# Linear attention layer on one core: the keys' feature map in float32 on four row groups, with the key-value product beside it by token tile

## The diff under test

The keys (`kT`) are kept in float32 instead of as two float32r parts; VectorE no longer makes the low part. The feature map takes one head at a time, with 32 rows of contraction and 64 columns, head `k` of each block of four into the bank `k`, for one token tile; the weight `fmap_k` holds the map four times, once for each 32 rows. VectorE empties two banks with one instruction. The key-value product of the sequence before is cut by token tile and stands, with the context's transposes, in front of the map of each tile. The order for one sequence becomes keys; for each tile product part, transposes, map; then attention; then values. The query map stands directly behind the query projection. On VectorE the context's low parts and the map's evictions come first, then the block-diagonal copy, the attention's output and the values' evictions. The wait for the transposes' banks at a group's start names the job that used the bank. The groups of the loop are written out as straight code.

```diff
-            kT = (sb("kT_hi", [P, KC, SK], F32R), sb("kT_lo", [P, KC, SK], F32R))
+            kT = sb("kT", [P, KC, SK])
...
+            m_banks = mem.enter_context(nc.psum_tensor("m_banks", [P, 4, 512], F32))
+            bank += [m_banks[:, i, :] for i in range(4)]
...
-                M_RING += [("kt", r, c) for c in range(KC)] + [("v", r, j) for j in range(NT)]
+                M_RING += [("kt", r, c) for c in range(KC)] + [("kmap", r, i) for i in range(HPC * NT)]
+                M_RING += [None] + [("v", r, j) for j in range(NT)]
                 M_RING += [("qt", 0, c) for c in range(KC)] if r == 0 else []
-                M_RING += [("kmap", r, i) for i in range(2 * NT)]
                 M_RING += [("qmap", 0, p) for p in range(NP)] if r == 0 else []
...
 # VectorE, one sequence
-                            for c in range(KC):
-                                dve.wait_ge(kt_hi, b * KC + c + 1)
-                                nc.vector.scalar_tensor_tensor(kT[1][:, c, :], m_bank(("kt", r, c))[:, 0:SK], bias_col[:, 1, c:c + 1],
-                                                               kT[0][:, c, :].bitcast(F32), ALU.add, ALU.subtract
-                                                               ).then_inc(kt_lo, 1)
...
+                            for j, (t0, n) in enumerate(TT):
+                                if not (mode == "last" and r == GB - 1):
+                                    lo_ctx(g, mode, r + 1, j)
+                                dve.wait_ge(kmap_mm, b * NT + j + 1)
+                                for half in range(2):
+                                    nc.vector.tensor_scalar(
+                                        kmap[0:n, j, half * 512:(half + 1) * 512].rearrange("p (k f) -> p k f", k=2),
+                                        m_banks[0:n, 2 * half:2 * half + 2, 0:KC * FD], 0.0, mask_cur[0:n, r % 2, j:j + 1],
+                                        ALU.max, ALU.mult).then_inc(kmap_ok, 1)
+                            if not (first and r == 0):
+                                kv_blocks(b - 1)
                             if mode != "sum":
                                 ternary(g, mode, r)
+                            if not (first and r == 0):
+                                attn_out(g, r)
...
 # TensorE
-                    def mapped_keys(g, r, i):
-
-                        j, half = divmod(i, 2)
+                    def mapped_keys(g, r, j):
+
                         t0, n = TT[j]
-                        dst = m_take(g, ("kmap", r, i))
-                        for cc in range(2):
-                            last = split_matmul(dst[0:n, cc * F4:(cc + 1) * F4],
-                                                [(cut(kT, slice(None), 2 * half + cc, slice(t0, t0 + n)), cut(bdk, slice(None)))])
+                        dst = [m_take(g, ("kmap", r, j * HPC + k)) for k in range(HPC)]
+                        for c in range(KC):
+                            for k in range(HPC):
+                                rows = slice(k * HD, (k + 1) * HD)
+                                last = nc.tensor.matmul(dst[k][0:n, c * FD:(c + 1) * FD], kT[rows, c, t0:t0 + n], fmap_k[rows, :],
+                                                        start=True, stop=True)
                         last.then_inc(kmap_mm, 1)
...
+                            for j in range(NT):
+                                if not (first and r == 0):
+                                    kv_part(b - 1, j)
+                                if not (mode == "last" and r == GB - 1):
+                                    transpose_ctx(g, mode, r + 1, j)
+                                if j == 0:
+                                    pe.wait_ge(kt_ok, (b + 1) * KC)
+                                mapped_keys(g, r, j)
...
                             else:
-                                kv(b - 1)
+                                attend(b - 1, (r - 1) % GB)
...
-                            pe.wait_ge(kt_lo, (b + 1) * KC)
-                            for i in range(2 * NT):
-                                mapped_keys(g, r, i)
-                            if r == 1:
-                                pe.wait_ge(qmap_ok, (g + 1) * NP)
-                            if not (first and r == 0):
-                                attend(b - 1, (r - 1) % GB)
```

More of the change, by code:

```diff
@@ L109, in flamingo_gated_layer, with map_block @@
                 wT[w] = (sb(f"w{w}T_hi", [P, KC, H], F32R), sb(f"w{w}T_lo", [P, KC, H], F32R))
-            bdk = (sb("bdk_hi", [P, F4], F32R), sb("bdk_lo", [P, F4], F32R))
+            fmap_k = sb("fmap_k", [P, FD])
             bdq = (sb("bdq_hi", [P, 2 * FD], F32R), sb("bdq_lo", [P, 2, 2 * FD], F32R))
-            def map_block(w, part, h):
+            def map_block(part, h):
                 rows, cols = slice(h * HD, (h + 1) * HD), slice(h % 2 * FD, (h % 2 + 1) * FD)
-                if w == "k":
-                    return bdk[part][rows, h * FD:(h + 1) * FD]
                 return bdq[1][rows, h // 2, cols] if part else bdq[0][rows, cols]
@@ L149, in flamingo_gated_layer @@
             abs_sum = sb("abs_sum", [P, NCH])
-            bank = [mem.enter_context(nc.psum_tensor(f"bank{i}", [P, 512], F32)) for i in range(8)]
+            bank = [mem.enter_context(nc.psum_tensor(f"bank{i}", [P, 512], F32)) for i in range(2)]
+            m_banks = mem.enter_context(nc.psum_tensor("m_banks", [P, 4, 512], F32))
+            bank += [m_banks[:, i, :] for i in range(4)]
+            bank += [mem.enter_context(nc.psum_tensor(f"bank{i}", [P, 512], F32)) for i in range(6, 8)]
             T_BANKS, M_BANKS = (0, 1), (2, 3, 4, 5)
@@ L169, in flamingo_gated_layer @@
             wsum_mm, w_t = sem("wsum_mm"), sem("w_t")
-            ctx_hi, x_hi, kt_hi, qt_hi, qmap_ok, kvbd_top = (sem(n) for n in (
-                "ctx_hi", "x_hi", "kt_hi", "qt_hi", "qmap_ok", "kvbd_top"))
+            ctx_hi, x_hi, kt_ok, qt_hi, qmap_ok, kvbd_top = (sem(n) for n in (
+                "ctx_hi", "x_hi", "kt_ok", "qt_hi", "qmap_ok", "kvbd_top"))
             den_ok, asum_ok, ternb_ok, w_ok, tanh_ok = (sem(n) for n in ("den_ok", "asum_ok", "ternb_ok", "w_ok", "tanh_ok"))
-            ctx_lo, x_lo, kt_lo, qt_lo, v_ok, kmap_ok, kvbd_bot, attn_ok, ln_step, xhat_ok, recip_ok = (
-                sem(n) for n in ("ctx_lo", "x_lo", "kt_lo", "qt_lo", "v_ok", "kmap_ok", "kvbd_bot",
+            ctx_lo, x_lo, qt_lo, v_ok, kmap_ok, kvbd_bot, attn_ok, ln_step, xhat_ok, recip_ok = (
+                sem(n) for n in ("ctx_lo", "x_lo", "qt_lo", "v_ok", "kmap_ok", "kvbd_bot",
                                  "attn_ok", "ln_step", "xhat_ok", "recip_ok"))
@@ L192, in flamingo_gated_layer, with modes @@
             T_RING = {"sum": t_ring(False), "gv": t_ring(True), "out": t_ring(True), "last": t_ring(True, last=True)}
+            def modes(g):
+                return "sum" if g < SUM_GROUPS else "gv" if g < GV_GROUPS else "out" if g < NG - 1 else "last"
             M_RING = []
             for r in range(GB):
-                M_RING += [("kt", r, c) for c in range(KC)] + [("v", r, j) for j in range(NT)]
+                M_RING += [("kt", r, c) for c in range(KC)] + [("kmap", r, i) for i in range(HPC * NT)]
+                M_RING += [None] + [("v", r, j) for j in range(NT)]
                 M_RING += [("qt", 0, c) for c in range(KC)] if r == 0 else []
-                M_RING += [("kmap", r, i) for i in range(2 * NT)]
                 M_RING += [("qmap", 0, p) for p in range(NP)] if r == 0 else []
@@ L205, in flamingo_gated_layer @@
                 "w": lambda g, r, i: (w_ok, (g - SUM_GROUPS) * GB + r + 1),
-                "kt": lambda g, r, i: (kt_lo, (g * GB + r) * KC + i + 1),
+                "kt": lambda g, r, i: (kt_ok, (g * GB + r) * KC + i + 1),
                 "qt": lambda g, r, i: (qt_lo, g * KC + i + 1),
                 "v": lambda g, r, i: (v_ok, (g * GB + r) * NT + i + 1),
-                "kmap": lambda g, r, i: (kmap_ok, (g * GB + r) * 2 * NT + i + 1),
+                "kmap": lambda g, r, i: (kmap_ok, (g * GB + r) * 2 * NT + i // 2 + 1),
                 "qmap": lambda g, r, i: (qmap_ok, g * NP + i + 1),
@@ L221, in wait_emptied @@
             def wait_emptied(pe, ring, nb, g, job):
[L223 to L229, removed]
+                n = ring.index(job) - nb
+                if ring[n] is None:
+                    n -= nb
+                if n >= 0 or g:
+                    kind, r, i = ring[n]
+                    pe.wait_ge(*EMPTIED[kind](g if n >= 0 else g - 1, r, i))
             def groups(eng, group):
@@ L235, in groups @@
                 yield
-                with eng.Fori(SUM_GROUPS, GV_GROUPS) as g:
+                for g in range(SUM_GROUPS, GV_GROUPS):
                     group(g, "gv")
@@ L445, in setup_small @@
                     def setup_small():
[L447 to L452, removed]
+                        act.wait_ge(zeros_ok, 2)
+                        act.wait_ge(setup_t, KC + 1)
```

(98 more changed lines are left out.)

## The computation

```python
q, k, v = heads(layernorm(x), Wq, bq), heads(ctx, Wk, bk), heads(ctx, Wv, bv)   # (B, NH, S, HD)
q_prime = relu(einsum('bhnd,fd->bhnf', q, Wqf))
k_prime = relu(einsum('bhnd,fd->bhnf', k, Wkf)) * mask[:, None, :, None]
kv      = einsum('bhnf,bhne->bhfe', k_prime, v)
qkv     = einsum('bhmf,bhfe->bhme', q_prime, kv)
qk_sum  = einsum('bhmf,bhf->bhm', q_prime, sum(k_prime, axis=2))
x = x + tanh(g_xattn) * ((qkv / (qk_sum + 1e-8)) @ Wo.T + bo)
x = x + tanh(g_ffn) * bitlinear_ffn(layernorm(x))    # ternary weights, 8-bit activations
```

## Baseline

| | before |
|---|---|
| median of 3 runs, us | 1433.02 (1429.95 to 1433.95) |
| the profiled execution's own time, us | 1432.31 |
| its span, us | 1430.6 |
| TensorE matmul busy, us (share) | 1371.1 (96%) |
| VectorE busy, us (share) | 956.8 (67%) |
| ScalarE busy, us (share) | 557.5 (39%) |
| granted TensorE clock, mean | 0.984 |

### One profiled run, no edit

The page is one execution under the profiler, slowest core; times in us unless marked ns, Lnnn a source line. Parts: engine busy times, 40 slices in busy tenths (PEclk is TensorE's granted clock), DMA queues, the critical chain, the costliest instruction groups (busy, mean ns, idle before and its releaser), DMA issues. The chain is left out here.

```text
span 1430.6 us, 27688 instructions
## 1 busy us (share of the span) xinstructions
PE 1371.1 (96%) x10673; PEld 1115.8 (78%) x10711; DVE 956.8 (67%) x1787; ACT 557.5 (39%) x967; POOL 185.5 (13%) x230
## 2 busy tenths in 40 slices
PE   6999999999999999999999999999669999999997
PEld 5888999899889989988999998999645555555553
DVE  5457556655755665575567557666558888898984
ACT  3442433342233224223323422332126565655554
POOL 1000000000000000000000000000034444444441
PEclk9999999999999999999999999999879999999999
DMA  5242233312112131311213131211261111111110
GB/s 163 73 152 72 72 95 107 107 50 72 52 55 68 55 91 30 92 50 58 65 57 91 41 81 50 56 50 44 60 230 45 45 66 44 66 44 65 45 37 22
DMA packets 89845, 100.78 MB, mean 70 GB/s; under 512 B 30673, under 2 KB 55793, under 8 KB 89617
## 3 DMA queue, kind: packets, MB, share of 16 engines
q1 hardware_dynamic: 89456, 98.77, 22.9%
q10 hardware_dynamic: 288, 0.52, 0.2%
HBM read 79.87 MB, written 19.40 MB: 69 GB/s over the span
## 5 line engine op out<-in xcount | busy, mean ns | idle before, releaser
L1331 PE MATMUL fbank<-wgvT,hT 128*128 128x512 bf16 x775 | 182.4, 383 | 5.6 <-DVE u L1202 2.5
L686 DVE TENSOR_TENSOR vones<-bank,bv_bc 128x512 f32<-128x512 f32 (+1 forms) x96 | 66.3, 691 | 176.8 <-PE bank L757 176.8
L755 PE MATMUL bank<-ctxT_hi,wkT_hi 128*128 128x362 f32 x512 | 175.0, 342 | 9.0 <-issue 5.8
L756 PE MATMUL bank<-ctxT_lo,wkT_hi 128*128 128x362 f32 x512 | 170.6, 333 | 0.0
L757 PE MATMUL bank<-ctxT_hi,wkT_lo 128*128 128x362 f32 x512 | 170.1, 332 | 0.0
L755 PE MATMUL bank<-wvT_hi,ctxT_hi 128*128 128x512 f32 (+1 forms) x384 | 160.1, 417 | 4.1 <-DVE kT_lo L671 2.6
L1331 PEld LDWEIGHTS fbank<-wgvT,hT 128*128 128x128 bf16 x800 | 73.9, 99 | 99.9 <-issue 11.5
L756 PE MATMUL bank<-wvT_lo,ctxT_hi 128*128 128x512 f32 (+1 forms) x384 | 151.6, 395 | 0.0
L757 PE MATMUL bank<-wvT_hi,ctxT_lo 128*128 128x512 f32 (+1 forms) x384 | 151.3, 394 | 0.0
L517 ACT ACTIVATE kT_hi<-bank,bias_col 128x361 fp32r<-128x361 f32 x128 | 71.8, 563 | 188.9 <-PE bank L757 188.9
L671 DVE SCALAR_TENSOR_TENSOR kT_lo<-bank,bias_col,kT_hi 128x361 fp32r<-128x361 f32 x128 | 72.8, 591 | 101.0 <-ACT kT_hi L517 100.4
(11 more groups left out here) (154 smaller groups left out, 2655.5 us busy)
## 6 DMA issues: line engine op xcount, KB each, us to landing
ctx_nat<-in_ctx SPq DMA_DIRECT2D x32, 512.0 KB, 5.1
w_stage<-in_L_ffn_w_gv SPq DMA_DIRECT2D x32, 512.0 KB, 4.6
w_stage<-in_L_ffn_w_out SPq DMA_DIRECT2D x16, 512.0 KB, 4.5
ctx_nat<-in_ctx SPq DMA_DIRECT2D x32, 210.0 KB, 5.6
x_nat<-in_x SPq DMA_DIRECT2D x8, 800.0 KB
attn_scratch<-attn_sb SPq DMA_DIRECT2D x32, 200.0 KB, 3.0
w_stage<-attn_scratch SPq DMA_DIRECT2D x25, 256.0 KB, 2.9
w_stage<-in_x SPq DMA_DIRECT2D x25, 256.0 KB, 3.0
```

The source lines that it names most:

```text
L686: nc.vector.tensor_tensor(vones[0:n, j, HD:HD + NH * HD], m_bank(("v", r, j))[0:n, :], bv_bc[0:n, :], ALU.add).then_inc(v_ok, 1)
L755: nc.tensor.matmul(out_, lh, rh, start=(k == 0), stop=False)
L756: nc.tensor.matmul(out_, lh, rl, start=False, stop=False)
L1331: last = nc.tensor.matmul(bank[GV[j % 2][w]][:], hT[:, c, :], wgvT[:, c, w * HID + j * 512:w * HID + (j + 1) * 512], start=(c == 0), stop= ...
```

## Expected

The prediction took TensorE to bound the attention stage. From 1433 us it added 25 for the sequences and 17 for the query map and took off 6 for straight code, 1469 us; it predicted 1466 us, range 1420 to 1498.

## Measured

Run time went up by 10.3%.

The changed kernel takes 1578.55 us (median of four runs, 1576.24 to 1582.43) against 1432.01 us: a ratio of 1.1025, 95% interval 1.0997 to 1.1053. It is 146.5 us slower; the profiled execution took 1576.24 us.

The account below looks back on a forecast made before the run.

Parts of the forecast that it names:

- the sign: Whole kernel: slower, given 0.71, against 0.22 for faster and 0.07 for within 0.3%.
- TensorE bounds the stage: Attention stage: TensorE hardly waits, so a change is worth what it takes from TensorE's queue less the waits it opens.
- the map would fall from 4.4 us to 2 or 3: Feature map of one sequence on TensorE: 4.4 us becomes 2 to 3 us with four row groups, saving about 2.
- The prediction's way to a faster kernel: Four row groups run at once, about 1.3 us per map, VectorE keeps pace: near 1405 us; faster was given 0.22.
- a tile's map would wait for VectorE: Map by token tile: TensorE waits for VectorE's evictions, about 1 us before the second tile and 0.3 before the third.
- the attention would wait 2.3 us for the copy: Before the attention: VectorE makes the block-diagonal copy only after the last two evictions, 2.3 us more wait.
- the map's saving and the waits together make a loss of about 0.8 us per sequence: Each sequence: waits of 3.6 us against a saving of 2 to 3; times 32, about 25 us slower.
- The forecast sum of 1469 us: Whole kernel: 1433 + 25 + 17 - 6 = 1469 us; the prediction itself was 1466 us.
- the query map would stand 2.1 us in each of eight groups: Query map directly behind the query projection: VectorE's last query part ends 2.1 us later, about 17 us together.
- straight code saves most of 5.8 us: Loop's turns: three TensorE stops, 5.8 us together, mostly saved by straight code; 6 us in the sum.

## Looking back

### Why the prediction had the sign and missed the size

The main cause is the place of the attention. The change put it directly behind the map of the last token tile, where VectorE first empties that tile's banks (1.4 us) and then makes the block-diagonal copy (0.7 us) that the attention reads. TensorE stands still 2.3 to 2.45 us in 31 sequences, 72.3 us in all, and in all but one of them its clock falls to 1.2 GHz in the stop or in the attention behind it: that takes 3.2 to 3.4 us in three of four sequences from the third group on, about 2.5 in the other, instead of 1.7, and often the first values are slow too. Put back behind the values and weight transposes, and in a group's first sequence between query projection and query map, it returned 16.1 of the 20.4 us that a group of four sequences had lost (a group that was straight code before the change, too: 122.95 us before, 143.32 after). With that stop merely filled by unused matmuls, the attention ran at the full clock in 1.78 us and the whole kernel returned 55.5 us of 146.5. So most of the time comes from one wait and from the clock behind it, with a similar share each: of the 20.4 us, four stops are 9.3, the lower clock about 9 (read from the starts in the group from 639.57 us: the attentions 5.4, the values 3.5) and the stop in front of the query map 2.0. Nearly nothing is left for the new map and the tile order themselves, from which the prediction expected a gain.

Point by point:

- That TensorE bounds the stage, and that what counts is its queue less the waits opened: right. VectorE lost 68 us of work and nothing came of it.
- That the map would fall from 4.4 us to 2 or 3, and save about 2: too much. It takes 1.05 us per full tile, 3.1 us per sequence, and before it took 4.34 in most sequences, a saving of 1.3. 32 instructions on four row groups took as long (1.05 us) as 32 of the product on two halves of the array (1.08 us). The Trainium skill, "TensorE: Matmul & The Clock Gate" (Measured speedup vs the span model), gives 3.07 times for four row tiles with 512 columns; here with 64 columns no run shows the same map on one row group, so that ratio is neither confirmed nor refuted. The prediction's way to a faster kernel needed a map of 1.3 us; four row groups were no faster per instruction than two halves.
- That a tile's map would wait for VectorE, 1 us before the second tile and 0.3 before the third: too long, 0.35 and 0.13 us. What was not in the sum is that the product's three parts cost 0.3 us more than the product in one piece (3.25 against 2.95), and that the four transposes of a tile of the next context, which now stand in front of the map, last 0.59 us to the map's start, without a wait for a bank, where 0.36 us passed before, when the values followed. "TensorEngine Tiling (Array Packing)" of the Trainium skill (Key Properties) says that a change of tiling mode drains the array; the 0.23 us agree with that, but no run took the change of mode away.
- That the attention would wait 2.3 us for the copy: right to the tenth.
- That the map's saving and the waits together make a loss of about 0.8 us per sequence, 25 us: the step that failed, by two terms of about the same size. The first is a term that it put at nothing without a reason, the clock behind the stop. The stop was treated as lost time only; the lower clock cost about 9 us in such a group, and filling the stop gave the kernel 55.5 us back. The second is the saving. Set against the 1.3 us of waits inside the tiles, it was to gain about 1.5 us a sequence, 48 us in all (the sum used 2.8, where the same text had put the saving at about 2). Measured, 1.3 us saved stand against 0.5 of waits, 0.3 of the product and 0.7 of the transposes, so nothing was gained. The forecast sum of 1469 us with 48 and 55.5 added is 1572.5, against 1578.55 measured. Neither term alone explains the miss: with the clock restored by the filled stop the kernel still took 1523.04 us, above the range's upper end of 1498.
- That the query map would stand 2.1 us in each of eight groups, 17 us: right, 16.0 us. With the attention behind the values, and in each group's first sequence between projection and map, the kernel took 1539.1 us; with the attention behind the values in all sequences 1553.6. The stop in front of the query map was 3.6 us in the first and 16.0 in the second.
- That straight code saves most of 5.8 us: the direction was right, the size too small. Before the change the three groups with a turn of the loop in them took 125.5 to 126.5 us and the later ones 122.95, so a turn cost 2.5 to 3.6 us and not 1.9, since behind two of the three the clock was low as well. The stops at the turns are gone after the change.
- That with a map of 1.3 us and only the last wait left it would end near 1405 us: not what happened, and the figure left out the 17 us of the query map that the sum has; with them its own figures give about 1419.

By groups, in the two profiled executions from query map to query map: 15.2 and 23.9 us lost in the first two, 16.9, 17.8 and 16.9 in the three that had a turn of the loop before, 20.4 in each of the last two, and 12.5 at the stage's start and behind the last query map: 143.9 us of span. What the map and the tile order are worth without the attention's move can be read only from the later groups, 4.3 us slower each, with 3.6 us of a new wait in front of the values among them; the kernels with the attention behind the values lost in the first two groups for a reason of their own, where ScalarE's weight sums came in front of the context's copies (1553.6 us) or probably ended so late that TensorE waited 12.5 us for a weight load (1501.4 us), so a whole time without that loss was not measured.

### What to carry to other kernels

When an engine that never waits is given one wait per iteration, ask for two prices: the wait itself, and the clock behind it, which here cost nearly as much again. A saving estimated from a similar computation is net only when what the new order puts around it (pieces, transposes, waits) has been subtracted; here that took all of it. A consumer of a copy belongs behind work that does not need the copy; if nothing else can stand there, even unused matmuls in the gap paid here. A computation that takes all banks at once waits for whoever empties them, so count the evictions that stand in front of the next wait, not the engine's busy share.

### What the runs showed of the hardware

Stops of TensorE of 2.3 to 2.45 us, behind the small matmuls of product and map and in front of the attention, were followed by the lower clock, 1.2 GHz, in 30 of 31 sequences (in the other the attention behind the stop took 1.78 us). A stop of 2.0 us, behind the query projection and in front of the query map, was not followed by it behind seven of eight stops after the change; in the kernel with the attention's stop filled the same stop came out either way. First the one exception after the change, then two of the filled kernel, each the window right behind the stop:

```profile
199.84:202.84 3.00, 3.00 (x12) 2.98 (x13) 0.00 (x0) 2.10 (x5) 0.00 (x0) 0.71 0.00 0
...
478.77:482.00 3.23, 3.23 (x13) 3.21 (x14) 0.00 (x0) 2.24 (x6) 0.00 (x0) 0.72 0.63 176
...
614.57:618.00 3.43, 3.43 (x19) 3.40 (x20) 0.00 (x0) 2.77 (x8) 0.00 (x0) 1.00 0.65 160
```

Before the change, stops of 1.8 us at two of the loop's turns were followed by a low clock (0.50 and 0.59 in the windows behind them) and one of 2.2 us by a full one.

Much shorter stops can cost the clock behind the small matmuls. In the three kernels with the attention behind the values, the stop between the last tile's map and the values is 0.86 to 1.1 us, and from the third group on the clock fell behind 9 of 69 of these. One of them, with the attention behind the values in all sequences (1501.4 us):

```profile
452.02 0.97 PE L893 MATMUL m_banks<-fmap_k,kT 32*105 32x64 f32 x32
453.85 0.63 PE L753 MATMUL m_banks<-wvT_hi,ctxT_hi 128*128 128x512 f32 x1 [0.86 <-DVE kmap L690]
...
454.10:457.40 3.30, 3.30 (x9) 2.53 (x9) 2.50 (x4) 0.67 (x1) 0.19 (x1) 0.50 0.00 0
```

So the length of a stop alone does not decide it: one of 0.86 us was enough at times, and most of those of 2.0 us after the change were not. That the small matmuls ahead have a part in it is likely from this, but no run put the same stop behind other work. With the attention's stop filled, the attention was at the full clock all 31 times; in the last of these sequences the clock had fallen earlier, at its last map, behind waits of 0.72 and 0.64 us, and was back.
